# Other PSUM banks for three projections, and first-chunk weight stores issued at once

**Trace summary.** The page is one execution under the profiler, slowest core; times in us unless marked ns, Lnnn a source line. Parts: engine busy times, 40 slices in busy tenths (PEclk is TensorE's granted clock), DMA queues, the critical chain, the costliest instruction groups (busy, mean ns, idle before and its releaser), DMA issues.

```text
span 2031.1 us, 22712 instructions; the slowest of 8 cores (2010.9 to 2031.1 us)
## 1 busy us (share of the span) xinstructions
PE 1548.7 (76%) x6304; PEld 636.5 (31%) x6304; DVE 885.5 (44%) x1176; ACT 731.4 (36%) x1110; POOL 428.7 (21%) x604
## 2 busy tenths in 40 slices
PE   2457334548978799679968898779967997879886
PEld 0123111213423244224423343324423442334332
DVE  7431126233326560665236451656056533556115
ACT  2112331301363333642274135432364136423452
POOL 1234223231021200320032111220042103120122
PEclk7789666767988899889988999889979998989998
DMA  4569323548532364236523453236523553335432
GB/s 131 166 200 321 122 86 120 191 137 277 168 110 74 121 200 148 73 99 208 161 81 104 158 190 114 75 114 198 158 67 104 196 166 100 95 120 166 135 118 75
DMA packets 117259, 286.78 MB, mean 141 GB/s; under 512 B 13712, under 2 KB 13712, under 8 KB 117136
## 3 DMA queue, kind: packets, MB, share of 16 engines
q1 hardware_dynamic: 93456, 228.69, 37.6%
q10 hardware_dynamic: 17280, 31.46, 4.5%
q0 software_dynamic: 6400, 25.17, 3.0%
HBM read 243.33 MB, written 41.94 MB: 140 GB/s over the span
## 4 chain that ended last, share of the span: by engine, by line
PE 58%; issue 11%; DVE 10%; ACT 9%; POOL 6%; DMA 3%; ACTq 1%; DVEq 0%; POOLq 0%; SPq 0%
PE pb L297 55%; POOL xbh L497 4%; DVE igs L494 2%; DVE igs L501 2%; ACT alpha L481 1%; ACT beta L487 1%; DVE scr L528 1%; ACT beta L484 1%; ACTq L585 1%; PE pb L356 1%; DMA wi_s<-ring 1%; POOL ring L279 1%; PE pb L360 1%; DVE scr L431 1%; ACT scr L516 1%
## 5 line engine op out<-in xcount | busy, mean ns | idle before, releaser
L297 PE MATMUL pb<-y_bf,ring 128*128 128x512 bf16 x2304 | 524.5, 391 | 32.6 <-POOL ring L279 21.1
L297 PE MATMUL pb<-xn_bf,ring 128*128 128x512 bf16 x1536 | 349.9, 387 | 42.5 <-DVE ring L279 18.8
L297 PEld LDWEIGHTS pb<-y_bf,ring 128*128 128x128 bf16 x2304 | 229.5, 100 | 331.9 <-issue 85.0
L494 DVE SCALAR_TENSOR_TENSOR igs<-ti_hf,beta 128x512 f32<-128x512 f16 x96 | 73.8, 769 | 454.8 <-ACT beta L490 454.7
L297 PE MATMUL pb<-ka_bf,ring 128*128 128x512 bf16 x512 | 165.6, 488 | 138.9 <-DVE scr L528 95.9
L297 PE MATMUL pb<-xk_bf,ring 128*128 128x512 bf16 x512 | 154.4, 462 | 134.9 <-ACT scr L516 72.3
L497 POOL TENSOR_TENSOR xbh<-igs,y_bf 128x512 f32<-128x512 f32 x96 | 110.6, 1152 | 617.5 <-DVE igs L494 617.5
L297 PEld LDWEIGHTS pb<-xn_bf,ring 128*128 128x128 bf16 x1536 | 150.4, 99 | 240.1 <-issue 74.9
L420 ACT ACTIVATE u_bf<-pb 128x512 bf16<-128x512 f32 x96 | 55.5, 600 | 417.9 <-PE pb L297 416.4
L501 DVE TENSOR_TENSOR_SCAN igs<-alpha,hc,xbh 128x512 f32<-128x512 f32 x96 | 123.3, 1284 | 162.9 <-POOL xbh L497 162.9
L297 PE MATMUL pb<-gg_bf,ring 128*128 128x512 bf16 x768 | 182.5, 401 | 12.3 <-DVE ring L279 7.2
(11 more groups left out here) (69 smaller groups left out, 1360.7 us busy)
## 6 DMA issues: line engine op xcount, KB each, us to landing
ring<-lwi_s SPq DMA_DIRECT2D x84, 384.0 KB, 3.1
ring<-lwg_s SPq DMA_DIRECT2D x84, 384.0 KB, 3.4
ring<-wi_s SPq DMA_DIRECT2D x84, 256.0 KB, 3.4
ring<-wg_s SPq DMA_DIRECT2D x84, 256.0 KB, 2.6
ring<-wo_s SPq DMA_DIRECT2D x56, 384.0 KB, 3.1
out<-x_sb ACTq DMA_DIRECT2D x64, 256.0 KB, 3.1
x_sb<-x ACTq DMA_DIRECT2D x56, 256.0 KB, 8.2
ring<-wr_s SPq DMA_DIRECT2D x56, 256.0 KB, 3.0
```

The source lines that it names most:

```text
L297: return e.matmul(p[:, :], rsv[:, kh * 128:(kh + 1) * 128], v, start=st, stop=sp)
L494: e.scalar_tensor_tensor(o, i, 1.0, b, ALU.add, ALU.mult),
```

**Starting point.**

| | before |
|---|---|
| time, median of 2 runs | 2033.66 us (2030.29 to 2037.03) |
| the profiled execution: its time | 2032.63 us |
| its span, slowest core (all cores) | 2031.1 us (2010.9 to 2031.1) |
| TensorE (PE) busy | 1548.7 us, 76% |
| VectorE (DVE) busy | 885.5 us, 44% |
| ScalarE (ACT) busy | 731.4 us, 36% |
| GpSimd (POOL) busy | 428.7 us, 21% |
| PE busy from 0 to 440 us (about chunk 0) | 203.15 us, granted clock 0.73 |
| PE busy from 666 to 892 us (a later chunk) | 189.94 us, granted clock 0.92 |

**Task.**

```python
xn = _layernorm(x)
# recurrence
gate = einsum('bsd,hd->bsh', xn, Wg)
u = einsum('bsd,hd->bsh', xn, Wi)
y = causal_depthwise_conv4(u, conv_w) + conv_b
ig = sigmoid(einsum('bsh,gh->bsg', y, lru_Wi) + lru_bi)
rg = sigmoid(einsum('bsh,gh->bsg', y, lru_Wg) + lru_bg)
alpha = exp(-8 * softplus(lam) * rg)
xbeta = sqrt(1 - alpha**2 + 1e-6) * ig * y
h[t] = alpha[t] * h[t-1] + xbeta[t]
attn = einsum('bsh,dh->bsd', gelu(gate) * h, Wo)
# feed-forward, with the position before mixed in
xr = mu_r * xn + (1 - mu_r) * xn_prev
xk = mu_k * xn + (1 - mu_k) * xn_prev
ffn = sigmoid(xr @ W_r.T) * (square(relu(xk @ W_k.T)) @ W_v.T)
out = x + attn + ffn
```

**Modification.** There are two parts. In chunk 0 the store of a cast weight block is written into GpSimd's queue right behind the cast, where it stood until the next block was fetched, behind whatever was planned in between. And the PSUM banks are dealt out anew: `Bu` goes from banks 4 to 7 to banks 2, 3, 0, 1; `Bwr` from 0, 1 to 4, 5; `Bg` from 2, 3 to 6, 7.

```diff
--- before.py
+++ after.py
@@ -250,20 +250,11 @@
         ring_state["i"] += 1
         return s
 
-    cvst = {"q": 0, "d": 0, "st": 0, "pend": []}
-
-    def flush_store():
-        while cvst["pend"]:
-            nm, j, s, rsv = cvst["pend"].pop(0)
-            P.op("gpsimd",
-                 lambda e, o=w_scr[nm].ap()[j * 128:(j + 1) * 128, :], i=rsv:
-                 e.dma_start(o, i),
-                 reads=[t_ring[s]], writes=[t_scr[nm][j]], sem=f"sd{s}", inc=16)
+    cvst = {"q": 0, "d": 0, "st": 0}
 
     def fetch_weight(nm, j, c):
         nb, K = W_GEOM[nm]
         if c == 0:
-            flush_store()
             q = cvst["q"] % 3
             cvst["q"] += 1
             s = 6 + cvst["d"] % 3
@@ -278,7 +269,10 @@
             eng = ("vector", "gpsimd")[(j + ord(nm[1])) % 2]
             P.op(eng, lambda e, o=rsv, i=stage: e.tensor_copy(o, i),
                  reads=[t_ring[2 * q], t_ring[2 * q + 1]], writes=[t_ring[s]])
-            cvst["pend"].append((nm, j, s, rsv))
+            P.op("gpsimd",
+                 lambda e, o=w_scr[nm].ap()[j * 128:(j + 1) * 128, :], i=rsv:
+                 e.dma_start(o, i),
+                 reads=[t_ring[s]], writes=[t_scr[nm][j]], sem=f"sd{s}", inc=16)
         else:
             s = next_slot()
             rsv = ring_view(s, K)
@@ -414,11 +408,12 @@
     def plan_B(c):
         P.scope = f"Bu{c}"
         for j in range(NH):
+            pu = (2, 3, 0, 1)[j % 4]
             s = fetch_weight("wi", j, c)
-            mm_group(4 + j % 4, s, D, xn_views, t_xn)
-            P.op("scalar", lambda e, o=uv(j, 3, T + 3), p=psum[4 + j % 4]:
+            mm_group(pu, s, D, xn_views, t_xn)
+            P.op("scalar", lambda e, o=uv(j, 3, T + 3), p=psum[pu]:
                  e.activation(o, p[:, :], AF.Copy),
-                 reads=[t_ps[4 + j % 4]], writes=[t_u[j]])
+                 reads=[t_ps[pu]], writes=[t_u[j]])
         P.scope = f"conv{c}"
         for j in range(NH):
             P.op("vector", lambda e, o=rot(scr2, j), i=uv(j, 0, T),
@@ -440,17 +435,17 @@
         P.scope = f"Bwr{c}"
         for j in range(ND):
             s = fetch_weight("wr", j, c)
-            mm_group(0 + j % 2, s, D, xr_views, t_xr)
-            P.op("scalar", lambda e, o=tile(tf_hf, j), p=psum[0 + j % 2]:
+            mm_group(4 + j % 2, s, D, xr_views, t_xr)
+            P.op("scalar", lambda e, o=tile(tf_hf, j), p=psum[4 + j % 2]:
                  e.activation(o, p[:, :], AF.Tanh, scale=0.5),
-                 reads=[t_ps[0 + j % 2]], writes=[t_tf[j]])
+                 reads=[t_ps[4 + j % 2]], writes=[t_tf[j]])
         P.scope = f"Bg{c}"
         for j in range(NH):
             s = fetch_weight("wg", j, c)
-            mm_group(2 + j % 2, s, D, xn_views, t_xn)
-            P.op("scalar", lambda e, o=tile(gg_bf, j), p=psum[2 + j % 2]:
+            mm_group(6 + j % 2, s, D, xn_views, t_xn)
+            P.op("scalar", lambda e, o=tile(gg_bf, j), p=psum[6 + j % 2]:
                  e.activation(o, p[:, :], AF.Gelu),
-                 reads=[t_ps[2 + j % 2]], writes=[t_gg[j]])
+                 reads=[t_ps[6 + j % 2]], writes=[t_gg[j]])
         for j in range(ND):
             P.op("gpsimd", lambda e, o=xnv(j, 0, 1), i=xnv(j, T, T + 1):
                  e.tensor_copy(o, i),
@@ -593,8 +588,6 @@
             plan_A(c + 1)
         plan_CE(c, mid if c + 1 < NCH else None)
         plan_D(c)
-        if c == 0:
-            flush_store()
 
     for j in range(ND):
         P.wait("sync", f"od{j}", 16 * NCH)
```

**Estimate beforehand.** Seven later chunks were taken as bound by TensorE, gaining 0 us, and the first by weight conversion, gaining 2 + 4 = 6 us off 2033.66; predicted 2028 us, range 2016 to 2040.

**Outcome.** The edit hardly moved the run time (-0.34%).

The kernel after the change takes 2027.31 us (median of 31 runs), the one before 2033.1 us (median of 30 runs). The ratio is 0.9966, with a 95% interval of 0.9952 to 0.998: 0.34% faster, 6.9 us of 2033.1. The forecast was 2028 us. In microseconds the interval is 4.1 to 9.8, so the time alone says that something was gained, and not which part gained it.

The account below looks back on a forecast made before the run.

Parts of the forecast that it names:

- No gain from the PSUM banks: Seven later chunks, bound by TensorE: rotation depth stays, so waits for old readers of banks stay; 0 us.
- The woven stores, 4 us: First chunk, projections interleaved with the scan: stores no longer delay about seven GpSimd casts, 0.58 us each; 4 us off.
- The last store of the input projection, 2 us: First chunk, after the input projection: store issued some 36 us earlier no longer holds VectorE's third cast; 2 us off.
- The way to the other side: Each chunk and 14 woven units: gate bank reuse and stores ahead of the scan's product wait about 1 us; near 2050 us.

Follow-up runs that it names:

- The stores alone: Against the kernel before, every cast block's store is issued at once, with the old PSUM banks; 0.9994 on one chip, 0.9956 on a second.
- the woven stores alone: Against the kernel before, only stores of the two feed-forward weights `W_k` and `W_v`, whose projections interleave with the scan, are issued at once, old banks; ratio 0.9994.

**Why the prediction was right, and where its terms were off.**

The kernel became 0.34% faster, 6.9 us, and the prediction had said 6 us. The main cause is the one that it named for the larger term: in the first chunk, which converts the weights, GpSimd issued the store of the block that VectorE had cast between the gate product and its own next cast, and TensorE waited for that cast. An issue takes about 0.58 us of GpSimd's in-order queue, and the change moves it ahead of that product, into time in which GpSimd waits for the recurrence. In the first chunk the output projection started 6.35 us earlier. That such issues cost their time on the path is shown by cutting each of these stores into four. In the old order the kernel then took 1.0062 of before (interval 1.0038 to 1.0086); with the same four stores issued at once, 0.9982 (0.9966 to 0.9999). One issue less on the path shortened TensorE's wait from 11.33 to 10.76 us, and four issues on it raised the wait to 12.75 us. With the four in the old order the output projection started 15.9 us later than with the four at once, and in neither kernel did the first cast for the output projection wait for a landing on any core, so what differs there is the place of the issues.

**No gain from the PSUM banks: right.** The prediction argued that each stage keeps as many banks as it had, so waits for old readers stay. With the new banks alone the ratio was 0.9997 (0.9975 to 1.0019), and the stretch from the first value matmul to the output projection stayed at 71.2 us (70.6 before, 67.2 after). The seven later chunks took 1569.9 us with the whole change and 1570.45 before it, and 1578.75 us with the new banks alone.

**The woven stores, 4 us: right in mechanism, too small.** The prediction counted seven GpSimd casts at 0.58 us: three between the first key (`W_k`) and the first value (`W_v`) matmul, four from there to the output projection. Over the five kernels that issue these stores at once as whole blocks, the stretch from the first key to the first value matmul averages 161.1 us and the next one, to the output projection, 67.3 us; over the three that keep the old order, 163.2 and 70.9 us. That is 2.1 + 3.6 = 5.7 us. The first is near three casts at 0.58 us (1.7 us). The second has four and should give 2.3 us; the rest, 1.3 us, fits a second effect at the end of the stretch, which the prediction left out. GpSimd's timeline of the kernel before, there:

```profile
428.63 1.05 POOL L279 CAST ring<-ring 128x1024 bf16<-128x1024 f32 x1
...
440.03 1.12 POOL L260 DMA_DIRECT2D wv_s<-ring  x2
441.14 1.05 POOL L279 CAST ring<-ring 128x1024 bf16<-128x1024 f32 x1
442.73 0.54 POOL L260 DMA_DIRECT2D wv_s<-ring  x1 [0.54 <-POOL ring L279]
...
445.45 1.47 POOL L279 CAST ring<-ring 128x1536 bf16<-128x1536 f32 x1 [2.18 <-DMA wv_s<-ring]
```

and of the kernel after:

```profile
426.51 1.04 POOL L270 CAST ring<-ring 128x1024 bf16<-128x1024 f32 x1
428.09 0.59 POOL L274 DMA_DIRECT2D wv_s<-ring  x1 [0.54 <-POOL ring L270]
...
437.90 0.58 POOL L274 DMA_DIRECT2D wv_s<-ring  x1
438.48 1.05 POOL L270 CAST ring<-ring 128x1024 bf16<-128x1024 f32 x1
440.07 0.54 POOL L274 DMA_DIRECT2D wv_s<-ring  x1 [0.54 <-POOL ring L270]
440.61 1.48 POOL L270 CAST ring<-ring 128x1536 bf16<-128x1536 f32 x1
```

Before, two stores were issued together at 440.03, the older of them 11.4 us after its block's cast had begun at 428.63. The first cast for the output projection reuses that block's ring slot and waited 2.18 us for the store to land. After, that store had gone out with its cast, at 428.09, and the wait is gone. From the stores at 440.03 to the last row it took 5.42 us before, from the store at 437.90 to the last row 2.71 us after. Other cores agree: in the three kernels that keep the old order that last cast waited 0.93 to 3.52 us on all 24 cores, for the landing on 16 of them by the profile's reading and for TensorE on 8; in the five that issue at once it waited on none of 40. No run took this wait away alone, so its share is read from traces and not measured by an edit.

**The last store of the input projection, 2 us: not borne out.** The prediction held that the third receptance block's cast waited for this store's landing, and counted 2 of the 6.09 us because the next slot would still wait. It does leave 34 us earlier, and its landing, 6.09 us on the chain of waits before, is off the chain. Between the two profiles of before and after, the stretch of the receptance (`W_r`) and gate projections did shrink by 1.6 us, from 55.4 to 53.8. But with every store but the woven ones issued at once it still took 55.0 us, and with all stores at once and the old banks 55.9. Another transfer can take the place of that landing: with all stores at once and the old banks, the chain has a weight load of 7.24 us at 115.96; with the whole change, a store of 7.78 us at 119.34. On one chip the two kernels with this store early took 52.65 and 52.05 us there, two with it late 53.9 and 53.4; on another the early ones took 55.9 and 55.0, the late ones 54.35 and 55.15. So it gave something between nothing and 1.6 us, which these runs do not settle. The weak step was to expect a fixed part of one wait to remain when the transfers around it were nearly as late; that these are the reason is read from the chains and not shown by an edit.

**The way to the other side did not happen.** The prediction feared a wait of 1 us for the gate's last banks, and a product for the scan held up by a store that waits for VectorE's cast. In the first 440 us the waits for the gate's readers stayed at 1.6 us; new ones are 0.8 us for a recurrence bank and 0.3 us for a receptance bank, and 1.7 us for the input projection's banks went away there. In the woven stretch GpSimd still stood idle for 7.52 us ahead of the product for the scan, until VectorE's operand came (7.51 us before).

By the averages over the kernels the two misses nearly cancel: 5.7 us in place of 4, and little in place of 2. In the two profiles of before and after alone, the terms came out at 4.8 us (1.4 and 3.4) and 1.6 us, nearer to the prediction. With a measured gain of anything from 4.1 to 9.8 us, that the total came out near 6 us owes something to luck.

The ratios alone could not have told this. The stores alone measured 0.9994 (0.997 to 1.0017) on one chip and 0.9956 (0.9928 to 0.9984) on another, with the same edit; beside the latter, the whole change measured 0.9973 (0.9947 to 1.0). On the chip of the 0.9994 no kernel with moved stores was clearly faster, though its first chunk was shorter: the one with the woven stores alone started its output projection at 440.9 us, those in the old order at 446.45 and 448.5 us, and its ratio was still 0.9994 (0.9976 to 1.0013). That stays open. The later chunks take 1570 to 1579 us in different executions whatever the kernel, as much scatter as the whole effect. The stretch from the first value matmul to the output projection took 67.0 to 67.7 us with these stores at once and 70.6 to 71.2 in the old order, in every profiled execution with whole stores.

**What to carry to other kernels.**

Where an engine both issues DMAs and computes, count each issue as an instruction in its queue, and put it where the engine would wait anyway, right behind its producer, not ahead of the next piece of work that another engine waits for. An issue that comes late can cost twice: its own time on the path, and the landing that the next user of the buffer waits for. When the expected effect is some tenths of a per cent, find the stretch in which it acts and compare that stretch over the cores, and enlarge the suspected cost in an experiment until the time can show it.

**What the runs showed of the hardware.**

The cost of a store on GpSimd hardly depends on its size. A whole block of 128 partitions with 1024 bfloat16 each, 256 KB, took 0.54 or 0.58 us to issue in the median of each weight, one of 1536 each, 384 KB, 0.54 us, and four quarters of 32 partitions took 2.00 us together, 0.50 us each. Cutting a store in four multiplied its cost in the queue by 3.4.

The time of the issue says nothing of the transfer. The Trainium skill, Perfetto Trace Analysis, section "DMA Instruction — SWDGE (GPSIMD)", states that the end shown for a GpSimd DMA is the end of descriptor generation and not of the data's movement. The trace agrees: an issue of 0.54 us at 114.43 had its data landed 6.09 us later.

How long a landing took went with the load on the DMA engines. The Trainium skill, DMA: Bandwidth & Descriptors, section "Anatomy of one DMA — SWDGE (gpsimd) path", fits about 2.0 us plus the bytes at 436 GB/s, by which 256 KB would take an estimated 2.6 us and 384 KB an estimated 2.9 us. In the first 440 us of the kernel before, the list of the store line has over 69 stores, 24 of them of 384 KB:

```profile
DMA to landing us min/median/max: 2.3/6.4/10.9
```

The list of DMA issues there has, by weight (count, size, median us from issue to landing):

```profile
lwi_s<-ring POOLq DMA_DIRECT2D x12, 384.0 KB, 8.2
...
wg_s<-ring POOLq DMA_DIRECT2D x12, 256.0 KB, 6.1
...
wk_s<-ring POOLq DMA_DIRECT2D x8, 256.0 KB, 3.2
...
wv_s<-ring POOLq DMA_DIRECT2D x5, 256.0 KB, 2.3
```

The trace agrees with the page where the DMA engines had little to do: they were busy 0.21 of the time from 224 to 323 us, in which the key blocks are stored, and 0.22 from 386 to 430 us, with value blocks. Where they were busy 0.82 of the time, from 110 to 166 us, the gate's blocks of the same 256 KB took 6.1 us, and that measurement decides there. What else differs between these stretches no run varied.
